# A graph network kernel: the spacing between indirect transfers is taken out, and 48 scatters change their block

### What is the reference?

```python
h = jnp.maximum(_layernorm(x, axis=-1), 0.0)                 # x: (3125, 128) f32
x = x + _L0_gnn_ref(h, edge_index, L0_gnn_W, L0_gnn_a)       # 50000 edges (src, dst), 4 heads
...
# _L0_gnn_ref, for each head hd of 4
h = inputs * W[hd]
s_src = h @ a[hd, :D]
s_dst = h @ a[hd, D:]
logits = s_src[src] + s_dst[dst]
e = jnp.exp(jax.nn.leaky_relu(logits, ALPHA))
rowsum = jax.ops.segment_sum(e, src, num_segments=N)
agg = jax.ops.segment_sum(e[:, None] * h[dst], src, num_segments=N)
h_prime = agg / rowsum[:, None]
outs.append(jax.nn.elu(h_prime))
...                                                          # mean of the 4 heads
x = x + _L1_gnn_ref(h, src, dst, edge_weight)
x = x + _L2_gnn_ref(h, edge_index, ...)
x = x + _L3_gnn_ref(h, edge_index, ...)
```

### What was edited?

The class that spaces the transfers is taken out, as is the pause in the opening of the sum. The 48 scatters beside the placing of the edges are taken out of that block; the first normalisation now has scatters 0 to 47 beside it and the scores have 48 to 390, which are 343. The semaphore that counted placed groups has no more use and goes too.

```diff
-class Spacing:
-    def __init__(self, tile, sem):
-        self.tile, self.sem, self.n = tile, sem, 0
-    def keep(self, pool):
-        self.n += 1
-        pool.memset(self.tile, 0.0).then_inc(self.sem, 1)
-        pool.wait_ge(self.sem, self.n)
...
-PUT_EARLY, PUT_BEFORE = 48, 102
+PUT_BEFORE = 48
...
 def put_records(pool, K, table, first, end, listed):
     for t in range(first, end):
         lanes = min(P, E - t * P)
         pool.indirect_dma_start(table, bass.IndirectOffsetOnAxis(ap=K["place"][0:lanes, t:t + 1], axis=0),
                                 K["record"][0:lanes, t, :], None).then_inc(listed[t % IN_FLIGHT], 16)
-        K["spacing"].keep(pool)
...
 # place_edges, gpsimd
             for b in range(NB):
                 pool.indirect_dma_start(x[:, b, :], None, x_dram, ...).then_inc(gathered[b % IN_FLIGHT], 16)
-                K["spacing"].keep(pool)
-            for g in range(PUT_EARLY // GROUP_E):
-                pool.wait_ge(placed, g + 1)
-                put_records(pool, K, table, g * GROUP_E, (g + 1) * GROUP_E, listed)
             wait_landed(pool, gathered, NB)
...
 # place_edges, vector
-                dve.sem_inc(placed, 1)
...
 # sum_neighbours, gpsimd
                     pool.indirect_dma_start(got[:, t % (HELD * PART), :], None, rec_dram, ...)
-                    if t < HELD * PART:
-                        pool.memset(pause[:, :], 0.0).then_inc(paused, 1)
-                        pool.wait_ge(paused, t + 1)
...
 # first_layer
-layer_norm_once(nc, K, h, "norm0", beside=lambda pool: put_records(pool, K, table, PUT_EARLY, PUT_BEFORE, listed))
+layer_norm_once(nc, K, h, "norm0", beside=lambda pool: put_records(pool, K, table, 0, PUT_BEFORE, listed))
```

More of the change, by code:

```diff
@@ L1120, in blank_table, with place_edges @@
         end_pass(nc)
-def place_edges(nc, K, x_dram, table, listed):
+def place_edges(nc, K, x_dram):
     EQUAL, FOUND = 3, 3
@@ L1136, in place_edges @@
         begun, v, equal, masked, found, taken = (c.sem(n) for n in ("begun", "v", "equal", "masked", "found", "taken"))
-        placed, zeroed, gathered = c.sem("placed"), c.sem("zeroed"), c.lanes("gathered")
+        zeroed, gathered = c.sem("zeroed"), c.lanes("gathered")
         x = K["x"]
@@ L1733, in sum_neighbours @@
     got = c.sb("got", [P, HELD * PART, RECORD])
-    pause, paused = c.sb("pause", [P, 4]), c.sem("paused")
     spare = got[0:LOAD_ROWS, 0:PART, :].rearrange("p r f -> p (r f)")
@@ L2087, in sort_edges @@
         blank_table(nc, K, table)
-        place_edges(nc, K, x_dram, table, listed)
+        place_edges(nc, K, x_dram)
     spread_parts(nc, K, "reach", K["reach"][:, :].unsqueeze(1), K["reach_rows"][:, :].unsqueeze(1))
@@ L3226, in gnn_kernel @@
             listed = kept.lanes("listed")
-            K["spacing"] = Spacing(kept.sb("pause", [P, 4])[:, :], kept.sem("paused"))
             sort_edges(nc, K, inner, src, dst, edge_weight, low, key, x, table, listed)
```

### Where does the old version spend its time?

The page is one execution under the profiler, slowest core; times in us unless marked ns, Lnnn a source line. Parts: engine busy times, 40 slices in busy tenths (PEclk is TensorE's granted clock), DMA queues, the critical chain, the costliest instruction groups (busy, mean ns, idle before and its releaser), DMA issues. The chain is left out here.

```text
span 4258.6 us, 43791 instructions
## 1 busy us (share of the span) xinstructions
PE 1503.5 (35%) x10631; PEld 933.2 (22%) x10631; DVE 2922.2 (69%) x5610; ACT 1413.3 (33%) x3645; POOL 1967.2 (46%) x2324
## 2 busy tenths in 40 slices
PE   3270201110000000000565541322221498999988
PEld 2150101110000000000222220111111386444444
DVE  5875599984678888988887866577878677132131
ACT  1442402111366567533011212344444553010011
POOL 0047778736777760002677771677777230000000
PEclk9995555555555555555887775555555799999999
DMA  3000000005776760000233332688887275868845
GB/s 143 16 21 1 4 1 1 1 1 157 200 196 190 196 170 0 0 0 19 60 91 101 101 91 60 208 258 261 257 260 236 61 204 180 331 225 277 279 144 194
DMA packets 215402, 553.60 MB, mean 130 GB/s; under 512 B 46178, under 2 KB 112412, under 8 KB 214405
## 3 DMA queue, kind: packets, MB, share of 16 engines
q0 software_dynamic: 99984, 272.83, 23.1%
q1 hardware_dynamic: 115188, 278.18, 19.2%
HBM read 485.70 MB, written 65.20 MB: 129 GB/s over the span
## 5 line engine op out<-in xcount | busy, mean ns | idle before, releaser
L2898 PE MATMUL fourth_bank<-fourth_tile,fourth_z 128*128 128x512 f16 (+1 forms) x2800 | 559.7, 362 | 19.8 <-DVEq L3059 10.1
L2257 POOL DMA_INDIRECT heads_got<-rec,heads_slot x416 | 482.3, 1159 | 134.7 <-issue 88.4
L1778 POOL DMA_INDIRECT sum_got<-rec,sum_slot x416 | 437.7, 1052 | 132.6 <-issue 68.8
L1103 POOL DMA_INDIRECT table<-edges_record,edges_place x391 | 419.8, 1074 | 123.7 <-POOL table_pause L264 107.4
L1374 POOL DMA_INDIRECT blend_got<-rec,blend_slot x416 | 401.9, 966 | 136.1 <-issue 123.7
L1474 PE MATMUL blend_count<-blend_mov,blend_stat 128*128 x1100 | 288.7, 406 | 231.6 <-DVE blend_stat L1429 213.3
L218 PE MATMUL edges_p_key<-kept_ident,edges_key_row 128*128 128x128 f32 x4 | 1.1, 427 | 981.6 <-DVEq L176 981.6
L2898 PEld LDWEIGHTS fourth_bank<-fourth_tile,fourth_z 128*128 128x128 f16 x2800 | 261.6, 99 | 311.6 <-issue 15.0
L1864 DVE TENSOR_TENSOR first_y<-first_y,sum_got 128x516 f32 x416 | 291.9, 702 | 33.3 <-DVE sum_got L1842 12.5
L2371 DVE TENSOR_TENSOR third_a_y<-third_a_y,heads_got 128x520 f32 x416 | 289.5, 696 | 1.3 <-DVE third_a_y L2371 0.2
L1428 DVE TENSOR_SCALAR blend_mov<-built_iota_low,built_low 128x800 f16 x550 | 248.7, 452 | 56.9 <-issue 47.9
(11 more groups left out here) (678 smaller groups left out, 4441.0 us busy)
## 6 DMA issues: line engine op xcount, KB each, us to landing
fourth_tile<-cs SPq DMA_DIRECT2D x100, 800.0 KB, 4.5
fourth_tile<-ct SPq DMA_DIRECT2D x100, 800.0 KB, 4.3
ct<-blend_cst SPq DMA_DIRECT2D x20, 1000.0 KB
heads_counts<-ct SPq DMA_DIRECT2D x25, 800.0 KB
cs<-heads_flipped SPq DMA_DIRECT2D x25, 800.0 KB, 5.4
attend_cnt<-ct SPq DMA_DIRECT2D x50, 256.0 KB, 3.0
sort_low_wide<-low SPq DMA_DIRECT2D x4, 3136.0 KB, 21.8
attend_cnt<-ct SPq DMA_DIRECT2D x25, 288.0 KB, 4.0
```

The source lines that it names most:

```text
L1103: pool.indirect_dma_start(table, bass.IndirectOffsetOnAxis(ap=K["place"][0:lanes, t:t + 1], axis=0), K["record"][0:lanes, t, :], None).the ...
L1778: pool.indirect_dma_start(got[:, t % (HELD * PART), :], None, rec_dram, bass.IndirectOffsetOnAxis(ap=slot[:, t:t + 1], axis=0)).then_inc(g ...
L2257: pool.indirect_dma_start(got[:, buf, r, :], None, rec_dram, bass.IndirectOffsetOnAxis(ap=slot[:, t:t + 1], axis=0)).then_inc(gathered[buf ...
L2898: last = pe.matmul(bank[m][:, 0:w], z2[s % 2][:, k, part, :], tile[:, n % RING, at:at + w], start=(k == 0 and part == 0), stop=(k == NB - ...
```

### What were the times without the change?

| | |
|---|---|
| profiled execution, its own time | 4261.19 us |
| span of the profile | 4258.6 us |
| busy: VectorE / GpSimd / TensorE / ScalarE | 2922.2 / 1967.2 / 1503.5 / 1413.3 us |
| the 25 gathers of x (L1155) | start from 248.4 to 294.4 us |
| the 391 scatters (L1103) | start from 295.8 to 892.9 us |
| the spacing writes (L264) x416, (L1782) x64 | 48.0 and 7.4 us busy, 115 ns each |
| last slots worked out (L1174) | starts at 331.0 us |
| scatter, issue to landing | 2.1 us median |

### What happened to the run time?

Faster: a run takes 1.1% less time than it did.

The kernel after takes 4214.8 us (median of 4 runs, 4213.3 to 4215.3), against 4261.2 us before: a ratio of 0.9886, 95% interval 0.9869 to 0.9904. That is 46 us less; the forecast was 52 us less. Run once more, later, it took 4209.7 us (4207.3 to 4213.4) against 4263.1 us for the kernel before on the same chip, a ratio of 0.9873 (0.9857 to 0.9890).

What follows compares the result with a forecast made beforehand. GpSimd's issuing, not its transfers, was taken to bound placing, normalisation and the sum's opening, VectorE the scores. Gains of 35 + 11 + 6 = 52 us gave 4209 us, 8 times in 10 between 4200 and 4226.

Steps and rivals of the forecast that it cites:

- Placing: Placing block: without the 48 early scatters, gathers of x end near 281 us and VectorE ends the block, about 35 us less.
- Normalisation: First normalisation: 48 back-to-back scatters take some 77 us instead of 90 for 54 spaced ones, 11 us less.
- Scores: Scores block: 343 scatters take 464 us and stay hidden beside VectorE's 491 us, 25 us to spare, no change.
- Sum: Opening of the sum, where VectorE waits 75.6 us for gathers: 64 gathers 0.1 us closer give 6 us.
- Nothing later takes it back: Stages after the gains: they follow one another, so the whole 52 us less stays, giving 4209 us.
- The strong way to slower: Scores: unspaced scatters back up, 2.1 us each, 720 us for 343, about 4420 us; slower by over 0.2% had chance 0.05.

### Why was the prediction right, and which of its terms were not?

The main cause: a block ends with the last of its engines, and in the placing that was GpSimd, issuing 48 scatters that nothing in the block needed. VectorE had worked out its last slots at 331 us and stood idle for 36.6 us. With those scatters taken out of the block, it stood idle for 0.5 us. Moving them alone, with all spacing kept, gave 4226.9 us, a ratio of 0.9919 to the kernel before, against 0.9886 for the whole change; taking the spacing out alone, with the scatters left where they were, gave 4238.6 us (0.9945).

By stage, from the profiles before and after: 37.3 us less by the end of the placing (1.0 of it before its first product), 12.5 less in the normalisation, 8.7 more in the scores, 4.5 less from the scores to the sum, 3.7 less in the sum, 4.2 more in the stages behind it; that is 45.1 us, the difference of the two spans. The forecast was 52 us less (4209 us, with 4200 to 4226 as its range), and 4214.8 us came out. Part of that closeness is luck: 4.5 us less between the scores and the sum, which I had not foreseen, made up for 4.2 lost behind it. (The 1.0 us before the first product is no effect of the change: that product starts anywhere from 247.5 to 250.8 us in the profiles.)

- Placing (the block that works out the edges' slots, with the 48 scatters taken out), forecast 35 us less: right, 36.3 measured. Its reason, that the block would then end with VectorE, is what the profile shows.
- Normalisation (48 scatters back to back beside it instead of 54 spaced ones), forecast 11 us less: right in size, 12.5 measured. The forecast took GpSimd from 90 us to 77, which is 13, and counted 11 without saying where the other 2 went; measured are 78.6 us. It also missed a price. It put some 8 of the 23.8 us between VectorE's last step and the scores down to the loading of weights. In the profile before, 13.8 of them go by until the last scatter's issue ends, then 5.0 until the first load is issued, and 5.0 for the loads. A block that ends on a scatter is left 4.2 to 5.0 us after that scatter's issue, one that ends on VectorE 0.5 us after it. With 40 scatters there instead of 48, VectorE was the last, and the stage took 80.0 us instead of 85.9. What GpSimd needs these 4 us for isn't shown.
- Scores, forecast no change: wrong, and the failed step of the forecast; they took 8.7 us more. I had asked only whether 343 scatters fit beside VectorE's 491 us. They do, with 62 us to spare instead of the 25 of the forecast (its own terms, 491 less 464, give 27). But I had put all delays, 32 us of them, on GpSimd's side of the account, and with back-to-back issue they moved to VectorE, which is the engine that sets the end there. In the steady stretches each scatter fell on the start of one of VectorE's product steps (128x400, two inputs in SBUF) and made it 0.63 us instead of 0.57; a pair of steps (1.22 us) was held to the 1.27 us from one scatter to the next. The steps took 574 ns with no scatters beside them, 579 with 343 spaced ones, and 606 (every second one, as a mean over the block) with 343 back to back; the block took 486.0, 487.6 and 496.7 us. Memsets of GpSimd in the scatters' place left the product steps at 574 ns (and cost the block 3.4 us in VectorE's other steps, above all copies). A spacing write after every second or fourth scatter brought the block back to 488.3 and 487.5 us.
- What decides who gives way is where in a product step a scatter starts. From 0.02 us before the step's start to 0.05 us behind it, the step became longer; from 0.09 us on, the scatter did. Of the product steps beside scatters, 179 of 387 were hit in the kernel after and 73 of 376 in the kernel before; a write after every fourth scatter left 54 of 444. A step is struck when GpSimd has only just begun with a scatter, some 2.1 us before that transfer lands, so it is GpSimd's work at the start of the issue that the trace points to; the same transfers issued by another engine weren't tried.
- Here the Trainium skill bears on it. SBUF — State Buffer, in "SBUF: two separate sides", says that VectorE and GpSimd share a pair of ports as an exclusive lock, and that a VectorE operation with two SBUF inputs contends only with a GpSimd one that reads SBUF. The runs agree with that: the products have two inputs in SBUF, memsets that only write cost them nothing, and scatters whose places are read from SBUF did. The products of the placing have one input in PSUM instead, and there neither gave way: where a gather of x started from 0.01 us before to 0.44 us behind the start of such a product, 32 times in five profiles, the product took 0.57 or 0.58 us and the gather 1.0. The same page of the Trainium skill also says that the one that starts first has the ports for its whole instruction and the other is fully blocked. For a scatter that starts inside a product the trace fits: however far in it started (0.09 to 0.43 us), it ended 1.41 to 1.43 us after the product's start, longer by what was left of the product. The other way round it doesn't: a scatter of 0.97 us made a product only 0.02 to 0.08 us longer.
- Sum (64 gathers in its opening each 0.1 us closer), forecast 6 us less: right, as far as it can be told. The two profiles give 3.7, but one pair doesn't measure it. Over all profiles, three with the pause took 634 to 638 us and eight without it 626 to 631, means 6.6 us apart, and VectorE's wait for those gathers fell by 5.8 us.
- "Nothing later takes it back": 4.2 us were lost in the stages behind the sum, whose code is the same. The repeated run of the kernel after lost the same there (2614.0 us both times, 2609.8 before), and won 4.4 more in the sum than the first time. In the other programs the stages behind the sum took 2608.0 to 2617.4 us; with only the pause put back into the kernel after they took 2609.5. So, by these single profiles, it isn't the move of the scatters as such; what shifts these stages wasn't tried.
- The strong way to slower, scatters that issue only as fast as one lands, 2.1 us each, didn't happen: they went out every 1.27 us over the whole block. (Its price, too, was added up wrong: 4209 and 229 us are 4438, not 4420.)
- Not foreseen: 4.5 us between the end of the scores and the first gather of the sum. The stretch from the first record store to that gather took 51.1 to 51.9 us in three programs (the kernel before, it with the spacing out, and one with no scatter beside the normalisation) and 46.8 to 47.7 in the others that were timed. The difference lies between the end of the last record store's issue and GpSimd's first instruction in the sum, 11.1 us before and 6.9 after. Its cause stays open.

Two changes that follow from this, 40 scatters beside the normalisation and a spacing write after every fourth of the rest, together took 4202.2 us (4195.3 to 4207.2), a ratio of 0.9851 to the kernel before, on the chip on which the kernel after took 4209.7 us (4207.3 to 4213.4). The gain of 11.7 us by the record stores is plain in the profiles; in the medians 7.5 us are seen. By the whole time it is less certain: the intervals of the two ratios overlap, though the slowest of the four runs (4207.2 us) is level with the fastest of the kernel after (4207.3).

### What carries over to other kernels?

Look at the end of each block for an engine that is alone there, and ask whether its work belongs to the block; then move it beside a stage whose bounding engine has room, and price the hand-over (4.2 to 5.0 us after a scatter here, 0.5 after VectorE). When side work is hidden beside a bounding engine, room is only half of the question: compare the mean time of the bounding engine's own steps with and without it. Two regular streams whose periods are nearly equal (1.22 and 1.27 us here) can fall in step, so that each turn of one is held to the other; here what mattered was at which point of a product the scatters kept starting. A small irregularity in the side stream, every second to fourth item, gave back 8 to 9 us of the block.

### What did the runs show of the hardware?

- The same spacing, a memset and a wait for it, cost 0.1 us after a scatter (1.37 for 1.27 us) but 0.6 us after a gather of x (1.91 for 1.30 us). The gathers of x differ from the scatters in direction and in their bounds check. The direction alone isn't it: the gathers of the sum, which have no bounds check, were 1.34 us apart with the spacing and 1.25 without. Whether it is the bounds check wasn't tried.
- Which of the two engines gives way depends on where in a product step (two inputs in SBUF, 0.57 us) a scatter (0.97 us) starts, not on how much work there is. A start from 0.02 us before to 0.05 us behind the step's start made the step longer, to 0.59 to 0.65 us (1442 steps in eleven profiles); a start 0.09 to 0.43 us into it made the scatter longer, up to 1.33 us (308 scatters). With 343 spaced scatters the means were 1066 ns for a scatter and 579 for a step; back to back, 971 and, for every second step, 606.
- Products with one input in PSUM neither slowed gathers of x nor were slowed by them (32 overlapping starts: 0.57 to 0.58 us and 1.0).
- Memsets of GpSimd (951 ns every 1.05 us) left two-input products at 574 ns but made copies of 128x400 take 738 ns instead of 397.
